# Ternary weight quotients rounded by the write to a 16-bit integer tile, and a new order of work on every engine

## What was changed

The tile `quant` becomes a 16-bit integer in place of a 16-bit float. The pass that added and subtracted 1.5 x 2^23 is gone: the quotient is rounded as it is written. `quantise` has one step fewer. All engines' lists, the table of the banks and the order of the input loads are new; below is a cut of each.

```diff
-        quant = sb("quant", [P, 2, CH], FP16)
+        quant = sb("quant", [P, 2, CH], I16)
-RATIO_STEPS = 7
+RATIO_STEPS = 6
...
                     ins = dve.scalar_tensor_tensor(groups(q), groups(wq[:, c, :]), 1.0 / SPLIT,
                                                    each_of(ginv, c), ALU.mult, ALU.mult)
                 elif step == 3:
-                    ins = dve.tensor_scalar(q, q, MAGIC, MAGIC, ALU.add, ALU.subtract)
+                    ins = dve.tensor_scalar(q, q, 1.0, -1.0, ALU.min, ALU.max)
                 elif step == 4:
-                    ins = dve.tensor_scalar(q, q, 1.0, -1.0, ALU.min, ALU.max)
-                elif step == 5:
                     dve.wait_ge(s_scaleB, k + 1)
...
                     ins = dve.tensor_tensor(diff[:, k % NDIFF, :], q, scaleB[:, k % 2, :], ALU.mult)
```

The loads on the sync queue:

```diff
             load_x(0, 0)
             load_x(0, 1)
+            load_query_key()
+            load_x(1, 0)
             load_modulation(1)
-            load_x(1, 0)
             load_out()
-            load_query_key()
             load_x(1, 1)
+            load_value()
             load_w(0)
-            load_value()
```

TensorE's list at its start (VectorE's has `queries_lo` and `key_bias` ahead of `gate`, `diagonals` and the first `quantise`):

```diff
+            columns()
             warm(5)
             warm(3)
-            columns()
-            warm(2)
-            warm(2)
-            warm(2)
             modulation("modA", SA, 4, P)
+            z_t("zT", 0, 0)
             modulation_t("modAT", 0, P)
+            query_key(0)
+            query_key(1)
             modulation("modG", GA, 2, P)
-            z_t("zT", 0, 0)
-            modulation_t("modGT", 1, P)
             wo_t()
             z_t("zT", 0, 1)
-            warm(2)
-            query_key(0)
-            query_key(1)
+            modulation_t("modGT", 1, P)
+            key_bias()
+            value_weights()
             vectors()
-            value_weights()
+            gate_rows()
             q_keys(0, 0, 0)
-            key_bias()
             q_keys(0, 0, 1)
```

VectorE's list in the first half of the hidden tiles (the same calls, laid anew):

```diff
             product(6)
+            product_lo(4)
+            quantise(4, 6)
             product(7)
-            quantise(4, 3)
-            product_lo(3)
-            product_lo(4)
-            quantise(4, 4)
-            quantise(5, 3)
             product_lo(5)
             product(8)
-            quantise(4, 5)
+            quantise(5, 1)
+            product_lo(6)
             product(9)
-            product_lo(6)
-            quantise(4, 6)
+            quantise(5, 2)
```

More of the change, by code:

```diff
@@ L28 @@
 BF16 = mybir.dt.bfloat16
-FP16 = mybir.dt.float16
+I16 = mybir.dt.int16
 ALU = mybir.AluOpType
@@ L53 @@
 MIN_SCALE = 1.0011717677116394e-08
-MAGIC = 1.5 * 2.0 ** 23
 SPLIT = 1.0 + 2.0 ** -9
@@ L69 @@
 _ORDER = [
-    ("cols", 7), ("modA", 5), ("modAT", 4), ("modG", 6), ("zT", 0, 0, 2), ("modGT", 6), ("woT", 0),
[10 rows of a table removed]
-    ("gate", 8, 3), ("up", 8, 6), ("gate", 9, 4), ("up", 9, 3), ("gate", 10, 1), ("up", 10, 7), ("gate", 11, 4),
[4 rows of a table removed]
+    ("cols", 1), ("modA", 2), ("zT", 0, 0, 5), ("modAT", 1), ("A", 0, 4), ("A", 1, 6), ("modG", 7), ("woT", 2),
[15 rows of a table added]
 ]
@@ L447, in _ @@
             rstd_of(1)
+            input_lo(0, 0)
             rstd_of(2)
-            input_lo(0, 0)
+            input_lo(0, 1)
             rstd_of(3)
-            input_lo(0, 1)
             input_lo(1, 0)
@@ L454, in _ @@
             values_lo(0)
+            values_lo(1)
             add_bias(0)
-            values_lo(1)
             values_lo(2)
@@ L462, in _ @@
             add_bias(3)
+            values_lo(5)
             inverse_deviation2(0)
-            values_lo(5)
-            inverse_deviation2(1)
             add_bias(4)
@@ L468, in _ @@
             values_lo(6)
+            inverse_deviation2(1)
             values_lo(7)
+            add_bias(6)
             inverse_deviation2(2)
@@ L473, in _ @@
             input_lo(2, 1)
-            add_bias(6)
             inverse_deviation2(4)
@@ L477, in _ @@
             inverse_deviation2(5)
+            accumulate(1)
             inverse_deviation2(6)
-            accumulate(1)
+            accumulate(2)
             inverse_deviation2(7)
-            accumulate(2)
             accumulate(3)
@@ L634, in _ @@
             input_chunk("zT", 0, 0)
+            queries_hi(0)
+            queries_hi(1)
             wo_copy()
             input_chunk("zT", 0, 1)
-            queries_hi(0)
-            queries_hi(1)
             cast(0)
+            value_weights_hi()
             cast(1)
-            value_weights_hi()
             cast(2)
             spread_scales(0)
+            gate_rows()
+            t_hi(0, 0)
+            spread_scales(1)
+            t_hi(0, 1)
+            cast(3)
             input_chunk("zT", 1, 0)
-            t_hi(0, 0)
-            gate_rows()
+            input_chunk("zT", 1, 1)
+            v_hi(0)
             input_hi(1, 0)
-            t_hi(0, 1)
-            input_chunk("zT", 1, 1)
-            spread_scales(1)
             input_hi(1, 1)
-            cast(3)
-            v_hi(0)
-            cast(4)
             magnitudes(3, 0)
-            v_hi(1)
             exponentials(0)
             exponentials(1)
+            v_hi(1)
             t_hi(1, 0)
+            v_hi(2)
+            cast(4)
+            v_hi(3)
+            spread_scales(2)
+            v_hi(4)
             prob_t(0)
-            v_hi(2)
+            cast(5)
+            prob_t(1)
             t_hi(1, 1)
             exponentials(2)
-            prob_t(1)
-            v_hi(3)
             magnitudes(3, 1)
-            spread_scales(2)
-            v_hi(4)
+            prob_t(2)
+            v_hi(5)
             exponentials(3)
-            prob_t(2)
             magnitudes(4, 0)
-            v_hi(5)
+            v_hi(6)
+            prob_t(3)
             exponentials(4)
-            prob_t(3)
-            v_hi(6)
+            spread_scales(3)
+            prob_t(4)
+            exponentials(5)
+            v_hi(7)
+            w_t(0, 0)
             magnitudes(4, 1)
-            prob_t(4)
-            v_hi(7)
-            exponentials(5)
+            prob_t(5)
             exponentials(6)
[L681 to L685, removed]
             w_t(0, 1)
@@ L688, in _ @@
             prob_t(6)
+            input_chunk("z2T", 0, 1)
             input_hi(2, 0)
-            input_chunk("z2T", 0, 1)
             input_hi(2, 1)
+            exponentials(7)
             w_t(1, 0)
             w_t(1, 1)
+            prob_t(7)
             w_t(2, 0)
-            prob_t(7)
             silu(0)
+            silu(1)
+            square(0)
             w_t(2, 1)
-            silu(1)
+            product_hi(0)
+            spread_scales(4)
+            silu(2)
+            square(1)
             w_t(3, 0)
[L700 to L703, removed]
+            product_hi(1)
             w_t(3, 1)
-            product_hi(1)
             silu(3)
+            square(2)
+            product_hi(2)
             silu(4)
-            square(2)
-            spread_scales(4)
+            square(3)
             silu(5)
-            square(3)
-            product_hi(2)
+            square(4)
+            product_hi(3)
             input_chunk("z2T", 1, 0)
-            square(4)
+            silu(6)
             input_chunk("z2T", 1, 1)
-            product_hi(3)
-            silu(6)
+            product_hi(4)
+            silu(7)
             square(5)
-            silu(7)
-            product_hi(4)
-            silu(8)
             square(6)
@@ L724, in _ @@
             product_hi(6)
+            silu(8)
             silu(9)
             square(7)
+            spread_scales(5)
+            silu(10)
             square(8)
-            silu(10)
             product_hi(7)
@@ L732, in _ @@
             product_hi(8)
-            spread_scales(5)
+            product_hi(9)
             silu(12)
+            w_t(4, 0)
+            w_t(4, 1)
+            silu(13)
             square(10)
-            product_hi(9)
             product_hi(10)
[L738 to L744, removed]
             square(11)
@@ L748, in _ @@
             product_hi(12)
+            w_t(5, 0)
+            w_t(5, 1)
+            silu(14)
+            silu(15)
             square(13)
@@ L751, in _ @@
             product_hi(13)
+            square(15)
             product_hi(14)
-            square(15)
             product_hi(15)
@@ L986, in quantise @@
                     ins = dve.tensor_tensor(diff[:, k % NDIFF, :], q, scaleB[:, k % 2, :], ALU.mult)
-                elif step == 6:
+                elif step == 5:
                     ins = dve.tensor_tensor(diff[:, k % NDIFF, :], diff[:, k % NDIFF, :], wq[:, c, :], ALU.subtract)
@@ L1029, in _ @@
             normalise(0)
+            normalise(1)
             modulation_rows(0)
-            normalise(1)
             modulation(0, SA, CA + 1, s_modA)
+            stats_of(2)
+            input_hi(0, 0)
+            queries_lo(0)
             modulation_rows(1)
-            stats_of(2)
+            stats_of(3)
             modulation(1, GA, GA + 1)
```

(289 more changed lines are left out.)

## What the kernel has to compute

```python
mod = (silu(c) @ wmod).reshape(2, 6, 1, -1)          # sa, ca, ga, sb, cb, gb
h = layernorm(x) * (1 + ca) + sa
x = x + ga * attention(h)                            # one head of width 256
h = layernorm(x) * (1 + cb) + sb
x = x + gb * ffn(h)

def ternary_quant(w, g=64):
    w = w.astype(bfloat16); w_g = w.reshape(-1, g)
    scale = clip(mean(abs(w_g), -1, keepdims=True), 1e-08, None)
    q = clip(round(w_g / scale), -1, 1)
    w_hat = (q * scale).reshape(w.shape)
    return w + (w_hat - w)
def ffn(x):
    gate, up = split(x @ ternary_quant(w_gate_up).T, 2)
    return rms_norm(silu(gate) * up) @ ternary_quant(w_proj).T
```

## Where the time went without the edit

| what | value |
|---|---|
| time, median of 3 runs | 121.01 us (120.21 to 122.6) |
| the profiled execution: its time, its span | 119.64 us, 117.8 us |
| PE busy (matmuls) | 109.3 us, 93% |
| VectorE busy | 101.0 us, 86% |
| ScalarE busy | 78.0 us, 66% |
| GpSimd busy | 55.2 us, 47% |
| share of the last chain: PE, VectorE | 60%, 23% |

### One profiled run, no edit

One profiled execution on the slowest core, in us unless ns is written; L12 is line 12 of the kernel. 1 busy time (PEld: TensorE's weight loads), 2 busy tenths in 40 slices (PEclk: granted clock), 3 DMA queues, 4 the chain that ended last, 5 costly groups with the idle time before them and its releaser, 6 DMA issues.

```text
span 117.8 us, 2266 instructions
## 1 busy us (share of the span) xinstructions
PE 109.3 (93%) x716; PEld 93.6 (79%) x716; DVE 101.0 (86%) x256; ACT 78.0 (66%) x192; POOL 55.2 (47%) x73
## 2 busy tenths in 40 slices
PE   6959996999999999999999999986999999999980
PEld 6938974798887899889987878754778778999970
DVE  0759999999996999999999999999999964728661
ACT  1305685899889789399998587993879959620000
POOL 5322542057075624782380778663524405990400
PEclk9999999999999999999999999999999999999998
DMA  3999989300210000000000200010000000000422
GB/s 123 294 286 400 411 329 390 91 0 0 67 30 0 0 0 0 0 6 3 0 0 0 9 0 0 29 63 0 0 0 0 6 0 0 0 0 8 178 89 89
DMA packets 5288, 8.55 MB, mean 73 GB/s; under 512 B 1430, under 2 KB 2716, under 8 KB 5276
## 3 DMA queue, kind: packets, MB, share of 16 engines
q1 hardware_dynamic: 4992, 7.87, 19.0%
q10 hardware_dynamic: 284, 0.53, 1.3%
HBM read 7.35 MB, written 1.05 MB: 71 GB/s over the span
## 4 chain that ended last, share of the span: by engine, by line
PE 60%; DVE 23%; issue 6%; DMA 5%; ACT 3%; ACTq 1%; DVEq 0%
PE bank L1362 23%; PE bank L1440 13%; PE bank L1420 9%; DMA wmod<-in_L_wmod 5%; PE bank L1320 4%; DVE bank L996 4%; PE bank L1388 3%; DVE quant L976 3%; DVE glo L1002 2%; PE bank L1273 2%; DVE z L944 2%; PE bank L1408 2%; DVE gsum L959 2%; DVE z L802 2%; PE bank L1429 1%
## 5 line engine op out<-in xcount | busy, mean ns | idle before, releaser
L1420 PE MATMUL bank<-hhi,wguT 128*128 128x512 f32 x64 | 26.3, 412 | 1.5 <-DVE hlo L853 0.9
L443 POOL TENSOR_TENSOR acc<-acc,sq 128x512 f32<-128x512 f32 x14 | 18.9, 1348 | 15.1 <-ACT sq L623 14.8
L1420 PE MATMUL bank<-hlo,wguT 128*128 128x512 f32 x64 | 25.3, 395 | 0.0
L1420 PEld LDWEIGHTS bank<-hhi,wguT 128*128 128x128 f32 x64 | 12.1, 189 | 5.7 <-DVE glo L1002 1.4
L1440 PE MATMUL bank<-wprT,ghi 128*128 128x256 f32 x64 | 15.6, 285 | 0.0
L1440 PE MATMUL bank<-wprT,glo 128*128 128x256 f32 x64 | 15.4, 283 | 0.0
L1002 DVE TENSOR_TENSOR glo<-bank,ghi 128x512 fp32r<-128x512 f32 x16 | 10.8, 680 | 3.8 <-ACT ghi L629 3.8
L1420 PEld LDWEIGHTS bank<-hlo,wguT 128*128 128x128 f32 x64 | 12.1, 188 | 2.3
L437 POOL TENSOR_TENSOR hlo<-h,hhi 128x512 fp32r<-128x512 f32 x6 | 8.6, 1426 | 11.3 <-ACT hhi L531 10.5
L1440 PEld LDWEIGHTS bank<-wprT,ghi 128*128 128x128 f32 x64 | 12.2, 191 | 0.3 <-issue 0.3
L611 ACT ACTIVATE sg<-bank 128x512 f32<-128x512 f32 x16 | 9.7, 605 | 4.1 <-PE bank L1420 4.0
(11 more groups left out here) (139 smaller groups left out, 287.7 us busy)
## 6 DMA issues: line engine op xcount, KB each, us to landing
raw<-in_L_ffn_w_gate_up SPq DMA_DIRECT2D x4, 512.0 KB, 8.3
x<-in_L_attn_hidden_states SPq DMA_DIRECT2D x4, 256.0 KB, 4.4
raw<-in_L_ffn_w_proj SPq DMA_DIRECT2D x2, 512.0 KB, 6.0
out<-x SPq DMA_DIRECT2D x4, 256.0 KB, 2.0
wqkv<-in_L_attn_w_qkv SPq DMA_DIRECT2D x3, 256.0 KB, 6.7
wmod<-in_L_wmod SPq DMA_DIRECT2D x1, 768.0 KB, 6.5
wmod<-in_L_wmod ACTq DMA_DIRECT2D x1, 512.0 KB, 5.7
wmod<-in_L_wmod SPq DMA_DIRECT2D x1, 256.0 KB, 5.4
```

The costliest lines, as they stand in the source:

```text
L443: pool.tensor_tensor(acc[:, b, :], acc[:, b, :], sq[:, u % NSQ, :], ALU.add).then_inc(s_acc, 1)
L1420: ins = pe.matmul(ps[:, :], wguT[:, c + (0 if name == "gate" else PR_CHUNKS), dc, t, :], half[:, dc, b, :], start=(dc == 0 and h == 0), st ...
```

## A guess before measuring

The prediction took TensorE to bound most of the span and VectorE the stretch from 60 to 85.6 us; 1.0 us there plus 0.5 us at the start gave 121.0 - 1.5 = 119.5 us, between 117.8 and 121.3 us.

## Measured

The kernel now needs 3.1% less time.

The kernel after takes 117.07 us (116.39 to 117.4, 4 runs) against 120.97 us before (120.21 to 122.6, 4 runs): a ratio of 0.9691, with a 95% interval of 0.9619 to 0.9763. That is 3.9 us less, where 1.5 us were forecast. The medians count every run, while the ratio leaves out slow runs such as the one of 122.6 us, so by the ratio the gain is 3.7 us. The profiled execution after took 117.4 us with a span of 115.6 us; the one before took 119.64 us with a span of 117.8 us. So the two traces differ by 2.2 us only: the profiled execution of before was 1.3 us quicker than its median, the one of after 0.3 us slower than its own.

The account below looks back on a forecast made before the run.

Parts of the forecast that it names:

- That the kernel gets faster, and mostly between 60 and 86 us: Whole kernel: 121.0 to 119.5 us, with 1.0 of the 1.5 us gain tied to the VectorE-led stretch from 60 to 85.6 us.
- a lighter VectorE: Stretch from 60 to 85.6 us: 0.8 us of passes there plus later work sliding forward, counted as 1.0 us of gain.
- The upper bound of 1.5 to 2 us: Stretch from 60 to 85.6 us: less VectorE work gives back no more than this, since TensorE's work is unchanged.
- The pass: Six chunks: 412 ns taken from each, 2.5 us of VectorE work; earlier passes help by letting later work slide forward.
- The start: First products of queries and keys: their weights and `uk`, before at 20.42 us, come earlier, counted as 0.5 us of gain.
- The other side: Slower integer clip and scale product: clips about 1,050 ns, critical stretch 2 to 3 us longer, about 123.5 us; over 2% slower 0.10.

## Looking back

### Why the prediction was wrong

Stated outright: most of the gain, 2.7 of 3.7 to 3.9 us, came because in the new order VectorE's instructions that work from SBUF no longer meet GpSimd's sums of squares just where TensorE waits for them. The numbers that show it: with GpSimd's sums cut from 512 to 8 columns, and nothing else changed, the old kernel fell from 120.72 to 118.09 us, and its hidden stage (first hidden matmul to first output matmul) from 37.62 to 35.11 us; the new kernel has 34.93 us there. With two useless additions given to GpSimd in the new kernel, just where VectorE makes the halves that TensorE needs next, that stage went back to 37.32 us and the kernel to 119.43 us. Removing the pass is second, and it pays only together with the new order.

- That the kernel gets faster, and mostly between 60 and 86 us: right. The chain in that stretch ran mostly through VectorE (17.2 of 25.3 us), and TensorE's stops there are gone.
- The step that failed: the prediction took VectorE's full busy time in that stretch for its own work, and sized the gain there by "a lighter VectorE", 0.8 us of passes plus work moved forward: 1.0 us. It measured 2.7 us (hidden stage 37.62 to 34.93 us). The busy time held waiting for GpSimd, a term that the prediction didn't have: in the trace before a pair of `hlo` took 2.37 us beside a sum of GpSimd and 1.28 us with the sums cut, a pair of `z` 1.50 and 0.72, a `quant` 1.94 and 1.21. These three alone come to 2.6 us. A row gave it away: the clip had a mean of 694 ns in that stretch, which the prediction priced at 412, while over the whole kernel (columns: count, ns min/median/max) its median was 418:

```profile
L981 DVE TENSOR_SCALAR quant<-quant x6: 381/418/980, 23.1 to 88.6; 128x1024 f16<-128x1024 f16 x6
```

- The upper bound of 1.5 to 2 us, read from TensorE's 1.42 us of idle time between 72 and 85.6 us, failed too. TensorE's busy time hides short stops: the stage shrank by 2.69 us though the idle time shown in it before was 1.45 us. The bound should have come from the pace: 128 hidden matmuls at about 0.24 us, with the transposes and the context products beside them, against the 37.62 us of the stage.
- The pass: counted as a lightening that helps everywhere. It didn't in the old order, where VectorE's busy time fell by 0.4 us only, as other instructions grew. With the pass alone removed from the old order the kernel took 120.32 us against 120.72, a ratio of 0.9965 whose interval includes 1. With the pass alone put back in the new order it took 118.79 us against 117.07. So the new order alone is worth 1.7 to 1.9 us, the pass alone 0.4 us, and both 3.7 to 3.9 us. What they give only together lies in attention: the new order has quantise steps there, and with the pass back TensorE stops for 0.9 and 0.2 us for VectorE and reaches the hidden stage at 62.00 us in place of 60.85.
- The start: 0.5 us of gain was counted for an earlier `uk`, a small column from VectorE that the first products of queries and keys waited for. That wait, 1.0 us, is gone, but the hidden stage begins 0.5 us later in the trace after than in the one before. Yet the trace before was a lucky one: its first modulation product began at 7.7 us, in two other executions with the same start at 9.1 and 9.6 us, and in four with the new order at 8.2 to 8.3 us. The first hidden matmul came at 60.34, 62.11 and 62.47 us in these three of the old order, and at 60.85, 59.64 and 60.15 us in three of the new order without the pass: 1.4 us earlier in the mean, with a scatter as large. That fits the part of the gain that lies ahead of the hidden stage, but it doesn't show its cause. In the execution of 9.6 us TensorE had stood still for 2.64 us ahead of that product, and from 12 to 15 us its granted clock was 0.50 (1.2 GHz in place of 2.4): four transposes of `z` took 1.06 us there, 0.60 us in the trace before. So that late load cost more than its own wait. With the loads alone in the new order the old kernel was slower (ratio 1.0051). Which part of the new start keeps the first product steady stays open.
- The other side, that the clip and the product with the scales run slower on integers: they don't. The clip takes 412 ns on integers, and the product with the scales has a median of 676 ns where it had 682.

The two additions of GpSimd put into the new kernel tell an overlap from a GpSimd that is merely quicker: TensorE's, VectorE's and ScalarE's lists were the same, VectorE's instructions grew by up to 1.06 us, and TensorE stopped for 2.0 us. The new order has little slack there: TensorE's ninth hidden pair began at 78.78 us, its second half, which needs the last low half, at 79.24, and VectorE delivered that at 78.86.

The Trainium skill, page "SBUF — State Buffer", section "Who interferes with whom", says that VectorE and GpSimd share one pair of ports: a VectorE instruction with two SBUF inputs contends with one of GpSimd that reads SBUF, and so does one in a two-port mode, which a cast or `tensor_scalar` can enter; there, whoever issues first holds the pair for the whole instruction and "the other **fully blocks**". The trace agrees: `hlo` and `quant`, with two SBUF inputs, and `z`, the cast and the small `gscale` each lasted until after the end of the GpSimd instruction that was running (1.23 us for a work of 0.17 us), and instructions with one operand in PSUM kept 0.68 us. In which mode an instruction ran no trace here shows.

### What to carry to other kernels

Compare the mean of an instruction with its shortest instance; where an engine looks full and its instructions have two durations, lay its timeline over GpSimd's before you count what work to remove. Then place the SBUF-to-SBUF work that TensorE waits for in GpSimd's gaps, or take the work off GpSimd there: taking the sums off GpSimd was worth 2.5 us of a stage of 37.6 us, while removing six passes of 0.41 us in the same order gave 0.4 us. And a saving of work off the critical path needs an order that uses it: alone it gave 0.4 us, with the new order 1.7 to 2.0 us.

### What was not expected of the hardware

- GpSimd's instructions hold up even a very short one of VectorE: 128x16 elements took 1.23 us in place of 0.17 us beside two additions and a sum in a row, and the loss went on to TensorE as a stop of 2.0 us.
- It goes both ways: GpSimd's sum that started at 76.19 us, while VectorE's `quant` ran until 76.83, took 1.78 us in place of 1.29.
- A write that rounds 128x1024 bf16 products to 16-bit integers costs the same as one to 16-bit floats (medians 1210 and 1216 ns), and so does the clip on them (412 and 418 ns).
